# Squares summed on the scalar engine, and a second feed-forward with SiLU, three rotating banks and a new place in the schedule

**Profiler page.** One profiled execution on the slowest core, in us unless ns is written; L12 is line 12 of the kernel. 1 busy time (PEld: TensorE's weight loads), 2 busy tenths in 40 slices (PEclk: granted clock), 3 DMA queues, 4 the chain that ended last, 5 costly groups with the idle time before them and its releaser, 6 DMA issues.

```text
span 3812.1 us, 79316 instructions
## 1 busy us (share of the span) xinstructions
PE 3390.7 (89%) x29449; PEld 2281.2 (60%) x29449; DVE 2682.5 (70%) x5933; ACT 2112.6 (55%) x4817; POOL 948.5 (25%) x1246
## 2 busy tenths in 40 slices
PE   3989999898998989899898989989899898999975
PEld 1566566565656656566565656656566566656644
DVE  5567776777777677776877777677776767777654
ACT  1647456474655647456464755647466464755622
POOL 4050411505023050411404032050411404032010
PEclk8999999999999999999999999999999999999976
DMA  2000000000000000000000000000000000000000
GB/s 68 1 29 2 24 10 15 18 2 23 10 24 9 8 26 2 23 10 15 18 2 26 7 23 10 7 26 2 23 10 21 12 2 29 5 23 7 13 15 3
DMA packets 53320, 57.36 MB, mean 15 GB/s; under 512 B 8848, under 2 KB 35280, under 8 KB 52944
## 3 DMA queue, kind: packets, MB, share of 16 engines
q1 hardware_dynamic: 52944, 52.30, 4.6%
HBM read 47.56 MB, written 4.72 MB: 14 GB/s over the span
## 4 chain that ended last, share of the span: by engine, by line
PE 59%; DVE 24%; issue 9%; ACT 5%; POOL 2%; DVEq 0%; DMA 0%; ACTq 0%; POOLq 0%
PE PS L1051 12%; PE PS L1058 9%; PE PS L1076 9%; PE PS L1220 4%; PE PS L1194 4%; DVE NMX L814 3%; PE PS L1205 3%; PE PS L1108 2%; DVE ATT L837 2%; DVE KP L312 2%; DVE ATT L839 2%; PE PS L1143 2%; ACT ATT L594 2%; PE PS L1258 1%; PE PS L1127 1%
## 5 line engine op out<-in xcount | busy, mean ns | idle before, releaser
L594 ACT ACTIVATE ATT<-PS,NMX 128x512 f32<-128x512 f32 x1024 | 694.0, 682 | 522.3 <-DVE NMX L814 520.5
L814 DVE TENSOR_REDUCE NMX<-PS 128x1 f32<-128x512 f32 x1024 | 650.4, 676 | 387.1 <-PE PS L1051 387.0
L1058 PEld LDWEIGHTS PS<-ID,ATT 128*128 128x128 f32 x4096 | 442.7, 142 | 380.8 <-issue 380.8
L1051 PE MATMUL PS<-QKT 64*128 64x512 f32 x2048 | 591.6, 653 | 72.9 <-ACT ATT L594 61.4
L1058 PE MATMUL PS<-ID,ATT 128*128 128x128 f32 x4096 | 563.3, 281 | 0.0
L1076 PE MATMUL PS<-ATT,VE 128*64 128x128 f32 x8192 | 554.8, 277 | 3.3 <-DVE CXT L806 3.3
L527 POOL COPY GSIL<-REC 128x512 f32<-128x512 f32 x128 | 78.4, 613 | 1848.5 <-DVE REC L811 1848.5
L1076 PEld LDWEIGHTS PS<-ATT,VE 128*64 128x64 f32 x8192 | 438.8, 137 | 59.0 <-issue 55.4
L602 ACT ACTIVATE ATT<-PS 128x512 f32<-128x512 f32 x768 | 428.2, 597 | 0.0
L921 DVE TENSOR_REDUCE MX<-PS 128x8 f32<-128x512 f32 x192 | 132.8, 691 | 250.9 <-PE PS L1194 249.9
L1051 PEld LDWEIGHTS PS<-QKT 64*128 64x128 f32 x2048 | 161.1, 188 | 239.8 <-ACT ATT L594 118.3
(11 more groups left out here) (189 smaller groups left out, 5684.0 us busy)
## 6 DMA issues: line engine op xcount, KB each, us to landing
X<-in_x SPq DMA_DIRECT2D x32, 256.0 KB, 2.9
X<-weights SPq DMA_DIRECT2D x64, 128.0 KB, 2.9
XN<-weights SPq DMA_DIRECT2D x64, 128.0 KB, 2.9
GSIL<-weights SPq DMA_DIRECT2D x64, 128.0 KB, 2.9
R<-weights SPq DMA_DIRECT2D x64, 128.0 KB, 2.9
out<-X1B SPq DMA_DIRECT2D x16, 256.0 KB, 2.4
WQKV<-in_wqkv SPq DMA_DIRECT2D x1, 768.0 KB, 4.5
WG<-in_wg_t SPq DMA_DIRECT2D x1, 576.0 KB, 5.5
```

The source lines that it names most:

```text
L594: act.activation(PR[:, u % NP, :], PS[:, plan.bank("scores", u), :], ACT.Exp, bias=NMX[:, u:u + 1], accum_out=SUM[:, u:u + 1]).then_inc(s. ...
L814: dv.tensor_reduce(NMX[:, u:u + 1], PS[:, plan.bank("scores", u), :], AX.X, ALU.max, negate=True).then_inc(s.neg_max, 1)
L1051: pe.matmul(PS[:, banks[half], :], QKT[rows, g, j % 2, t * P:(t + 1) * P], QKT[rows, g, 2, :], start=True, stop=True).then_inc(s.s_psum, 1)
L1058: last = pe.transpose(PS[:, bank, k * P:(k + 1) * P], PR[:, v % NP, k * P:(k + 1) * P], ID[:, :])
```

**Old kernel.**

- median of 3 runs: 3809.74 us (3808.87 to 3810.24)
- profiled execution: 3814.54 us, span 3812.1 us
- TensorE busy: 3390.7 us (89%)
- VectorE busy: 2682.5 us (70%)
- ScalarE busy: 2112.6 us (55%)
- GpSimd busy: 948.5 us (25%)
- chain that ended last: TensorE 59%, VectorE 24%, issue 9%, ScalarE 5%, GpSimd 2%

**Computes.**

```python
# layer 0
q = _rms_norm((inputs @ Wq.T).reshape(b, l, H, DH), q_norm_w)    # 16 heads of 64
k = _rms_norm((inputs @ Wk.T).reshape(b, l, KV, DH), k_norm_w)   # 4 heads of 64
...                                          # rotary, softmax attention, @ Wo.T
h = jax.nn.silu(g) * u                       # 16 experts and a shared one
# layer 1
...                                          # windowed attention, gelu feed-forward
gate = fp4_linear(x, w_gate)                 # 128 -> 352
y = fp4_linear(x, w_up)
h = jax.nn.silu(gate) * y
return fp4_linear(h, w_down)                 # 352 -> 128
# each layer
x = x + s * _silu(ffn)
```

**Modification.** Five things are changed. ScalarE squares each of the five heads of a projection in an instruction of its own, with the sum of the row accumulated by that instruction; VectorE's reduction is gone. The feed-forward's gate uses Silu in place of Tanh with a scale of 0.5, so that VectorE has one product in place of two, and so has the final gate. Gate and up results of layer 1 rotate through its three banks in place of two fixed ones. Some waits of the tail are moved: the transpose of XL one step later, the gate and up products three steps later, with one step per token tile in place of two. In slots 42 to 45 the tail moves two steps per slot.

```diff
+TWICE = range(FIRST + NCH + 1, FIRST + NCH + 5)
...
                         tail = moved(tail)
+                        if n in TWICE:
+                            tail = moved(tail)
...   (ScalarE, layer 0)
-                            act.activation(SQ[:, i, :, :],
-                                           PS[:, bank, 0:GH * DH].rearrange("p (h d) -> p h d", d=DH), ACT.Square)
+                            if p >= 4:
+                                act.wait_ge(s.rstd_qk, past.rstd_qk + p // 2 - 1)
+                            for h in range(GH):
+                                last = act.activation(SQ[:, i, h, :], PS[:, bank, h * DH:(h + 1) * DH], ACT.Square,
+                                                      accum_out=SS[:, p % 4, h:h + 1])
+                            last.then_inc(s.sumsq, 1)
...   (VectorE, layer 0)
-                            if p >= 4:
-                                dv.wait_ge(s.rstd_qk, past.rstd_qk + p // 2 - 1)
-                            dv.tensor_reduce(SS[:, p % 4, :], SQ[:, i, :, :], AX.X, ALU.add).then_inc(s.sumsq, 1)
...   (ScalarE, layer 1)
-                        act.activation(TG1[t % 2][:, 0:IF], PS[:, b0_, 0:IF], ACT.Tanh, scale=0.5)\
-                            .then_inc(s.ftanh_done, 1)
-                        yield
+                        act.activation(TG1[t % 2][:, 0:IF], PS[:, BL1[2 * t % 3], 0:IF], ACT.Silu)\
+                            .then_inc(s.fsilu_done, 1)
                         yield
...
-                    act.activation(TG1[0], PS[:, b0_, :], ACT.Tanh, scale=0.5).then_inc(s.fd_tanh, 1)
+                    act.activation(TG1[0], PS[:, b0_, :], ACT.Silu).then_inc(s.fd_silu, 1)
...   (VectorE, layer 1)
-                        dv.wait_ge(s.ftanh_done, past.ftanh_done + t + 1)
-                        ch.link(dv.scalar_tensor_tensor(FH[:, t, :], TG1[i][:, 0:IF], 1.0, PS[:, b0_, 0:IF],
-                                                        ALU.add, ALU.mult))
+                        dv.wait_ge(s.fsilu_done, past.fsilu_done + t + 1)
                         dv.wait_ge(s.fup_psum, past.fup_psum + t + 1)
-                        dv.scalar_tensor_tensor(FH[:, t, :], FH[:, t, :], 0.5, PS[:, b1b, 0:IF],
-                                                ALU.mult, ALU.mult).then_inc(s.fh_ready, 1)
-                        yield
+                        dv.tensor_tensor(FH[:, t, :], TG1[i][:, 0:IF], PS[:, BL1[(2 * t + 1) % 3], 0:IF], ALU.mult)\
+                            .then_inc(s.fh_ready, 1)
...
-                    ch.link(dv.scalar_tensor_tensor(fo, TG1[0], 1.0, PS[:, b0_, :], ALU.add, ALU.mult))
-                    ch.link(dv.scalar_tensor_tensor(fo, fo, 0.5, S1[:, :, :].rearrange("p t h -> p (t h)"),
-                                                    ALU.mult, ALU.mult))
+                    ch.link(dv.tensor_tensor(fo, TG1[0], S1[:, :, :].rearrange("p t h -> p (t h)"), ALU.mult))
...   (TensorE, layer 1)
-                    for _ in range(3):
+                    for _ in range(4):
                         yield
                     pe.wait_ge(s.ln_done1, past.ln_done1 + 3)
                     turn(b2_, XL).then_inc(s.hl_psum, 1)
...
-                        if c % 2 == 1:
+                        if c >= 2:
                             yield
...
                     turn(b2_, XN1).then_inc(s.xqt_psum, 1)
-                    yield
+                    for _ in range(4):
+                        yield
...
-                        else:
-                            pe.wait_ge(s.fh_ready, past.fh_ready + t)
+                        if t >= 2:
+                            pe.wait_ge(s.fh_ready, past.fh_ready + t - 1)
...
-                        pe.matmul(PS[:, b0_, 0:IF], xt, WFG[:, 0:IF], start=True, stop=True)\
+                        pe.matmul(PS[:, BL1[2 * t % 3], 0:IF], xt, WFG[:, 0:IF], start=True, stop=True)\
                             .then_inc(s.fgate_psum, 1)
-                        pe.matmul(PS[:, b1b, 0:IF], xt, WFG[:, IF:2 * IF], start=True, stop=True)\
+                        if t >= 1:
+                            pe.wait_ge(s.fsilu_done, past.fsilu_done + t)
+                        pe.matmul(PS[:, BL1[(2 * t + 1) % 3], 0:IF], xt, WFG[:, IF:2 * IF], start=True, stop=True)\
                             .then_inc(s.fup_psum, 1)
-                        yield
                         yield
```

More of the change, by code:

```diff
@@ L114 @@
               r2_ready=1, res2_ready=1, hl_psum=1, hl_ready=1, ff1_psum=4, gelu_done=4, ff2_psum=1, s1_ready=1,
-              xq_ready=1, xqt_psum=1, xqt_ready=1, fgate_psum=NT, fup_psum=NT, ftanh_done=NT, fh_ready=NT, fh_quant=1,
-              fht_psum=3, fht_ready=3, fd_psum=1, fd_tanh=1, out_ready=1, stored=16)
+              xq_ready=1, xqt_psum=1, xqt_ready=1, fgate_psum=NT, fup_psum=NT, fsilu_done=NT, fh_ready=NT, fh_quant=1,
+              fht_psum=3, fht_ready=3, fd_psum=1, fd_silu=1, out_ready=1, stored=16)
 class Plan:
@@ L275, in build @@
             r2_ready res2_ready hl_psum hl_ready ff1_psum gelu_done ff2_psum s1_ready
-            xq_ready xqt_psum xqt_ready fgate_psum fup_psum ftanh_done fh_ready fh_quant fht_psum fht_ready
-            fd_psum fd_tanh out_ready""".split()
+            xq_ready xqt_psum xqt_ready fgate_psum fup_psum fsilu_done fh_ready fh_quant fht_psum fht_ready
+            fd_psum fd_silu out_ready""".split()
         sems = {n: ctx.enter_context(nc.semaphore(n)) for n in names}
@@ L688, in layer1 @@
                     act.activation(CT1[:, :], PS[:, b0_, :], ACT.Copy).then_inc(s.ct1_ready, 1)
-                    for _ in range(4):
+                    for _ in range(5):
                         yield
@@ L978, in layer1 @@
                     yield
-                    dv.wait_ge(s.fd_tanh, past.fd_tanh + 1)
+                    dv.wait_ge(s.fd_silu, past.fd_silu + 1)
                     dv.wait_ge(s.s1_ready, past.s1_ready + 1)
                     fo = TG1[1]
-                    ch.link(dv.scalar_tensor_tensor(fo, TG1[0], 1.0, PS[:, b0_, :], ALU.add, ALU.mult))
-                    ch.link(dv.scalar_tensor_tensor(fo, fo, 0.5, S1[:, :, :].rearrange("p t h -> p (t h)"),
-                                                    ALU.mult, ALU.mult))
+                    ch.link(dv.tensor_tensor(fo, TG1[0], S1[:, :, :].rearrange("p t h -> p (t h)"), ALU.mult))
                     dv.tensor_tensor(OUT[:, :, :], X1B[:, :, :], fo.rearrange("p (t h) -> p t h", t=NT), ALU.add)\
```

**Forecast.** The prediction took VectorE, not TensorE, to bound the kernel behind the attention steps. Per sequence 10.5 + 1.9 - 4.5 = 8 us, over about 15 sequences 125 us, gave 3685 us, range 3620 to 3775.

**After the run.** The edit hardly moved the run time (+0.23%).

The changed kernel took 3819.65 us (median of 12 runs) against 3809.09 us: ratio 1.0023, 95% interval 1.0015 to 1.0031. It is slower by a quarter of a per cent, where 125 us less was forecast.

What follows compares the result with a forecast made beforehand.

Steps and rivals of the forecast that it cites:

- I expect no table load more: On ScalarE, Tanh goes and Silu comes earlier, before the next exponentials, so no table loads are added.
- VectorE's saved time behind the experts: Reductions, gate products and a final product leave VectorE, which bounds the part behind the attention steps: 10.5 us per sequence.
- The wait for XL: In the attention steps, transposing XL later takes most of TensorE's 1.94 us wait for the second layer norm.
- the 16 reductions that leave VectorE: Sixteen sum reductions of the projections, 484 ns each, leave VectorE in every sequence.
- took back 4.5 us: In about five slots with all four banks taken, projections wait for rotary products behind the squares: 4 to 5 us per sequence lost.
- five slots at 1.6 less 0.48 us: Slots where heads, projection, gate and up fill four banks: at most 1.6 us added on ScalarE, less 0.48 us.
- the prediction's first claim: Behind the attention steps VectorE, not TensorE, bounds the kernel: busy 60.67 of 74 us, its gaps at the start.
- VectorE's relief itself: Work leaving VectorE per sequence through reductions, gate products and the final product: 10.5 us together.
- The price of five squares with their reads: On ScalarE, per projection, squares of at most 218 ns and reads of 196 ns: 2.07 us in place of 437 ns.

**Why the prediction was wrong.**

The prediction was 125 us faster; measured were 10 us slower, 3819.65 against 3809.09 us.

**Main cause: the Gelu were split by exponentials.** The step that failed is "I expect no table load more": the prediction looked at the table loads of Tanh and Silu only. It read the new step counts of the tail (layer 1, moved step by step between the slots of layer 0) for the transpose of XL, the input of layer 1's own feed-forward, but not for the Gelu behind it. One step later, the second and the third Gelu stand on either side of one attention slot's exponentials. Around them ScalarE loads its tables four times per sequence in place of two, 1283 ns each, thirty loads more in all. The loads stand in a chain that TensorE waits on: 38.0 us in total for the Gelu ahead of the second product, a wait that is not among the longest of before. With the four Gelu put together again, and what hangs on them up to the gate products moved along, the kernel took 3748.0 us in place of 3819.65; with only the transpose of XL and the Gelu moved by that step in the kernel before, 3864.8 us in place of 3810.3. The Trainium skill, "ScalarE: Activation LUTs", section "Rules for kernel authors", says to group functions by table set and do all of one set before switching; these two runs agree, at 54 to 72 us for two switches more in each of some 15 sequences.

**Second cause: a wait was moved ahead of ready work and not shortened.** The prediction took VectorE's saved time behind the experts as time off the end, where TensorE waited 3.29 us for the last quantising pass over FH, the product of gate and up. VectorE does finish the quantising earlier, but the tail at twice the pace puts the FH transposes at slot 46, ahead of two slots of projections, in place of slot 49. TensorE works in order and waited 3.21 us there. In 12 of 14 sequences a lower clock followed: in one of them, from the transposes to the end of the last product the granted clock was 0.64 of full, part of the stretch at 1.2 GHz, and the same matmul records took 7.94 us in place of 5.24 us at full clock. This is not a new loss but one that the change kept: in the kernel before, the same matmuls ran at 0.64 to 0.80 of full in all 14 sequences, as here behind the wait of 3.29 us:

```profile
2084.60:2091.70 7.10, 7.09 (x42) 5.21 (x43) 1.29 (x2) 4.44 (x9) 1.74 (x4) 0.76 0.02 3
```

With the transposes, the last product and the final gate one step later in the changed kernel, the wait was 1.47 us, the clock full in all 14 sequences, and the kernel took 3769.9 us.

**The wait for XL moved, and was not saved.** The prediction took 1.9 us per sequence from TensorE's wait for the transpose of XL. Waits of TensorE before and after (us in total, times, longest):

```profile
PE PS L995 <- DVE XL L742: 45.9, 17, 13.2
```

```profile
PE PS L1257 <- ACT QP L704: 38.0, 16, 2.5
PE PS L1084 <- ACT ATT L597: 36.1, 15, 2.5
...
PE PS L994 <- DVE XL L749: 15.3, 2, 10.6
```

30.6 us left the XL transpose and 36.1 us came to the next transposes (line 1084). These wait for exponentials, and the exponentials, in one sequence for 4.83 us, for a row maximum that VectorE has queued behind the layer norm and the quantising. With the Gelu together and the FH transposes later, both at once, the kernel took 3720.5 us, and 36.2 us of this wait are still in it. That they are what is missing to the 3685 us of the forecast is an estimate: no run took this wait out.

**The squares: the gain was too large.** The prediction let the 16 reductions that leave VectorE pay 0.48 us each and took back 4.5 us where a projection waits for the rotary products of the one before, 3.2 us per sequence in net. (Its own terms, five slots at 1.6 less 0.48 us, make 5.6 us and not 4.5.) With the squares alone put into the kernel before, it became 34.8 us faster, some 2.3 us per sequence; with the squares alone taken out of the changed kernel, it took 3822.08 us, the same within the noise. Put in alone, all they gave came behind the first down product, where the wait for the last quantising pass fell from 3.29 to 2.25 us and the matmuls behind it took 6.93 us on average in place of 7.64. In the changed kernel that wait is 3.21 us with them and 3.54 us without, and there the matmuls behind it took longer with them, 7.48 us against 6.79. In the expert slots ahead of it, one loop shows why little came. A projection, its squares, the value copy and the rotary products follow each other until its bank is free. Starts of two projections in a row, in the changed kernel without the squares and with them:

```profile
2064.10 0.91 PE L1106 MATMUL PS<-WQKV,XNA 128*128 128x384 f32 x2 [2.48 <-DVE ATT L842]
...
2067.41 0.91 PE L1106 MATMUL PS<-WQKV,XNA 128*128 128x384 f32 x2 [0.35 <-DVE ATT L842]
```

```profile
2054.36 0.91 PE L1107 MATMUL PS<-WQKV,XNA 128*128 128x384 f32 x2 [2.28 <-DVE ATT L843]
...
2057.59 0.91 PE L1107 MATMUL PS<-WQKV,XNA 128*128 128x384 f32 x2 [0.28 <-DVE ATT L843]
```

3.31 us became 3.23 us, and so in nearly all sequences: here the longer squares cost the chain about what the reduction had cost. The gap ahead of this one did shrink, from 6.18 to 5.24 us, and the whole stretch from the first gate to the first down product from 35.25 to 34.72 us. VectorE's wait for the value copy in its first rotary step shows the other side, 200.3 us in total where the reduction had waited 94.0 us in the kernel before. That stretch took 34.7 to 35.3 us in all eight kernels measured, with VectorE busy 32.34 us of it before and 27.70 us after. So the prediction's first claim, that VectorE bounds it, was too strong: a VectorE that is nearly gap-free was not the only thing that set the pace there. The first five slots are also fuller for TensorE now, by the two pairs of gate and up products that left the attention, which the prediction did not count: TensorE has no wait there, and is busy 30.54 us in the stretch in place of 28.91.

**What held.** VectorE's relief itself, 8.7 us in a stretch of 74 us where 10.5 us were forecast per sequence. The price of five squares with their reads, which is within its bound of 2.07 us, since they start 0.20 us apart, though a square and a read list 229 and 213 ns where the prediction took 218 and 196. And, without the two losses that the prediction had not seen, 3720.5 us is inside the range of 3620 to 3775, 35 us above its forecast.

**What to carry to other kernels.**

When a generator's steps are moved, list the functions of ScalarE in their new order and count the table loads, also for steps that the change is not about: one moved step put exponentials between Gelu and cost 54 us in the kernel before. Time saved on one engine reaches the end only if the in-order engine behind it has something to do: place a wait behind the other work that is ready, not ahead of it. Before a busy engine is called the bound of a stretch, follow one resource round its loop (here a PSUM bank, from projection to projection), and price the new work on that loop. When two kernels are compared, compare the granted clock behind their waits too: here the same matmuls took 5.24 us in one sequence and 7.94 us in another of the same kernel.

**What the runs showed of the hardware.**

A change of table costs 1.28 us on ScalarE and nothing more: in the changed kernel the load ahead of the first Gelu shown started 0.02 us after the instruction before it ended, and the Gelu 0.01 us after the load; 94 of the 95 loads there started 0.01 to 0.03 us after the instruction before them. The Trainium skill, "ScalarE: Activation LUTs", section "What ACT_TABLE_LOAD costs", gives 1283 ns, as here, and a drain of 1380 ns beside it; no drain of that size stands before these loads.

In the changed kernel the same wait of 3.21 us was followed by full clock in two sequences (FH transposes 1.53 us) and by the lower level in ten (2.82 us, granted clock 0.64 of full over the stretch). With the Gelu together and the transposes later, a wait of 1.47 us was followed by full clock in 11 sequences and by the lower level in two. No run here shows what decides between the two.

A Square of 64 columns with its accumulator read lists 229 and 213 ns, but five of them started 0.20 us apart, so their durations overlap and their sum is an upper bound about twice too high.
